# Writing the next graph's probability blocks ahead of the read of the graph at hand, in a graph attention layer

**Trace summary.** One profiled execution on the slowest core, in us unless ns is written; L12 is line 12 of the kernel. 1 busy time (PEld: TensorE's weight loads), 2 busy tenths in 40 slices (PEclk: granted clock), 3 DMA queues, 4 the chain that ended last, 5 costly groups with the idle time before them and its releaser, 6 DMA issues.

```text
span 803.5 us, 19616 instructions
## 1 busy us (share of the span) xinstructions
PE 698.4 (87%) x5820; PEld 600.3 (75%) x5820; DVE 467.1 (58%) x2147; ACT 516.8 (64%) x1560; POOL 456.1 (57%) x508
## 2 busy tenths in 40 slices
PE   4747499898998989899898989999898989989798
PEld 3546469687786968788796968778696878879597
DVE  4563756657475665747565665746566574756330
ACT  3442767667586866768586766758686676858533
POOL 2340665665766566576666566576656657666543
PEclk9857699999999999999999999999999999999999
DMA  8035251634425261533526163442526153341600
GB/s 251 5 87 165 79 160 48 199 88 144 147 85 163 69 207 58 173 118 115 149 83 192 47 198 88 144 147 85 163 69 209 56 174 116 109 152 46 191 27 27
DMA packets 86547, 96.99 MB, mean 121 GB/s; under 512 B 18433, under 2 KB 78081, under 8 KB 86529
## 3 DMA queue, kind: packets, MB, share of 16 engines
q1 hardware_dynamic: 83440, 96.63, 40.0%
q10 hardware_dynamic: 3088, 0.14, 0.3%
HBM read 54.80 MB, written 41.94 MB: 120 GB/s over the span
## 4 chain that ended last, share of the span: by engine, by line
DMA 29%; PE 28%; SPq 14%; ACT 12%; DVE 9%; issue 7%; POOL 1%; ACTq 0%; DVEq 0%; POOLq 0%
DMA blocks_dram<-prob_blocks 21%; PE ps L280 20%; SPq L210 9%; ACT prob L553 8%; DMA pT<-blocks_dram 7%; DVE prob L720 3%; DVE prob_blocks L737 2%; PE ps L338 2%; SPq L203 2%; ACT L553 2%; SPq L217 2%; PE ps L351 1%; ACT kT L541 1%; DMA g2c<-in_L_gnn_ln_g 1%; PE ps L386 1%
## 5 line engine op out<-in xcount | busy, mean ns | idle before, releaser
L553 ACT ACTIVATE prob<-prob,row_min 128x128 f32<-128x128 f32 x512 | 197.9, 392 | 5.4 <-DVE row_min L720 5.2
L978 POOL TENSOR_TENSOR h_lo<-prob,h_hi 128x512 fp32r<-128x512 f32 x128 | 162.6, 1292 | 63.3 <-ACT h_hi L571 62.5
L967 POOL TENSOR_TENSOR prob<-prob,inv_sum 128x512 f32<-128x512 f32 x128 | 131.9, 1042 | 113.6 <-DVE inv_sum L728 111.5
L384 PE MATMUL ps<-w_hi,h_hi 128*128 128x256 f32 x512 | 147.1, 287 | 0.0
L386 PE MATMUL ps<-w_hi,h_lo 128*128 128x256 f32 x512 | 144.2, 282 | 0.1
L385 PE MATMUL ps<-w_lo,h_hi 128*128 128x256 f32 x512 | 144.0, 281 | 0.0
L720 DVE CUSTOM_DVE_ANT_0 prob<-ps,mask 128x128 f32<-128x128 f32 x512 | 112.2, 284 | 39.5 <-PE ps L338 36.8
L280 PE MATMUL ps<-x2T_hi,w_hi 128*128 128x512 f32 x256 | 111.3, 435 | 10.0 <-ACT x2T_hi L535 8.2
L559 ACT CAST oT_hi<-ps 128x256 fp32r<-128x256 f32 x64 | 23.9, 374 | 128.6 <-PE ps L351 128.6
L280 PE MATMUL ps<-x2T_hi,w_lo 128*128 128x512 f32 x256 | 101.7, 397 | 0.0
L566 ACT ACTIVATE prob<-ps,ff_bias 128x512 f32<-128x512 f32 x128 | 88.3, 690 | 18.2 <-PE ps L280 17.6
(11 more groups left out here) (85 smaller groups left out, 1429.5 us busy)
## 6 DMA issues: line engine op xcount, KB each, us to landing
blocks_dram<-prob_blocks SPq DMA_DIRECT2D x256, 128.0 KB, 3.0
pT<-blocks_dram SPq DMA_DIRECT2D x64, 512.0 KB, 3.8
x_in<-in_x SPq DMA_DIRECT2D x16, 512.0 KB, 3.6
x_res<-in_x SPq DMA_DIRECT2D x32, 256.0 KB, 3.5
out<-y_out SPq DMA_DIRECT2D x64, 128.0 KB, 3.6
pT<-in_L_gnn_W SPq DMA_DIRECT2D x2, 1024.0 KB, 10.0
adj_in<-in_adj SPq DMA_DIRECT2D x16, 64.0 KB, 3.2
stage_a<-in_L_gnn_Wq SPq DMA_DIRECT2D x1, 256.0 KB, 5.8
```

Source lines behind the costliest of these rows:

```text
L384: pe.matmul(ps[:, bank, 0:H], h_hi[:, f, rows], w2_hi[:, f, :], start=(f == 0), stop=False)
L553: last = act.activation(prob[:, j, h, :], prob[:, j, h, :], ACT.Exp, bias=row_min[:, j, h:h + 1], scale=-1.0, accum_out=row_sum[:, j, h:h ...
L967: nc.gpsimd.tensor_tensor(prob[:, j, hs, :], prob[:, j, hs, :], inv_sum[:, j, hs].unsqueeze(2).broadcast_to([P, R, S]), ALU.mult).then_inc ...
L978: nc.gpsimd.tensor_tensor(h_lo[:, f, :], h_f32[:, f, :], h_hi[:, f, :], ALU.subtract).then_inc(h_lo_ok, 1)
```

**Timings so far.**

| what | value |
|---|---|
| time, median of 3 runs (lowest to highest) | 804.53 us (802.94 to 804.67) |
| the profiled execution's own time, its span | 805.26 us, 803.5 us |
| PE busy | 698.4 us, 87% of the span |
| DVE, ACT, POOL busy | 58%, 64%, 57% |
| chain that ended last | DMA 29%, PE 28%, SPq 14%, ACT 12%, DVE 9%, issue 7% |
| of it the four block writes | 21% DMA, 9% SPq (L210) |
| of it the read into pT | 7% |
| attend, L351: PE idle ahead of it | 50.2 us, 50.0 of them for the read into pT |
| block writes, issue to landing (median) | 3.0 us |
| read into pT, issue to landing (median) | 3.8 us |
| DMA engines busy for the queue of these transfers | 40% of 16 engines' span |

**Reference program.**

```python
nx = _layernorm(x, ln1_g, ln1_b)
q, k, v = (nx @ Wq + bq), (nx @ Wk + bk), (nx @ Wv + bv)      # each as (B, S, HEADS, HEAD_DIM)
scores = jnp.einsum('bqhd,bkhd->bhqk', q, k) / np.sqrt(HEAD_DIM)
scores = jnp.where(adj_mask[:, None, :, :], scores, NEG)
attn = jax.nn.softmax(scores, axis=-1)
out = jnp.einsum('bhqk,bkhd->bqhd', attn, v).reshape(B, S, H)
x = x + out @ Wo + bo
nx = _layernorm(x, ln2_g, ln2_b)
return x + jax.nn.gelu(nx @ W1 + b1, approximate=False) @ W2 + b2
```

**Change tried.**

`turn_probs` is split in two. `send_blocks(j)` waits for the transposed squares and issues the four writes; `fetch_probs(j)` waits for their landing and for the previous reader of `pT[j]`, and issues the read. The writes of graph j+1 are now issued ahead of the read of graph j; in the loop the stores of graphs 2 and 3 come after both last reads. The number and the size of the transfers are unchanged: four writes and one read per graph. The other engines' programs are unchanged.

```diff
-            def turn_probs(i, j, blocks, attended):
+            def send_blocks(j, blocks):
 
                 hold_for(sp, blocks_ok, blocks, sp_passed)
-                wait(sp, pe_pv, attended)
                 for a in range(R):
                     sp.dma_start(blocks_dram[j, :, :, a, :].rearrange("b k f -> k b f"),
                                  prob_blocks[a * D:(a + 1) * D, j % 2, :, :, :].rearrange("k b h q -> k b (h q)")
                                  ).then_inc(blocks_out[j], 16)
-                wait(sp, blocks_out[j], i * 64 + 64)
+
+            def fetch_probs(i, j, attended):
+
+                hold_for(sp, blocks_out[j], i * 64 + 64, sp_passed)
+                wait(sp, pe_pv, attended)
...
+            send_blocks(0, 1)
             for j in range(G):
-                turn_probs(0, j, 0 * G + j + 1, 0 * G - G + j + 1)
+                if j < 3:
+                    send_blocks(j + 1, j + 2)
+                fetch_probs(0, j, j - G + 1)
...
-                turn_probs(i + 1, 0, i * G + G + 1, i * G + 1)
+                send_blocks(0, i * G + G + 1)
+                send_blocks(1, i * G + G + 2)
+                fetch_probs(i + 1, 0, i * G + 1)
                 store(i - 1, 0, behind[0])
-                turn_probs(i + 1, 1, i * G + G + 2, i * G + 2)
+                send_blocks(2, i * G + G + 3)
+                fetch_probs(i + 1, 1, i * G + 2)
                 store(i - 1, 1, behind[1])
-                turn_probs(i + 1, 2, i * G + G + 3, i * G + 3)
+                send_blocks(3, i * G + G + 4)
+                fetch_probs(i + 1, 2, i * G + 3)
+                fetch_probs(i + 1, 3, i * G + 4)
                 store(i - 1, 2, behind[2])
-                turn_probs(i + 1, 3, i * G + G + 4, i * G + 4)
                 store(i - 1, 3, behind[3])
```

More of the change, by code:

```diff
@@ L240, in _ @@
             load_x_res(1, 1, G + 2)
+            send_blocks(0, G + 1)
             for j in range(G):
-                turn_probs(1, j, 1 * G + j + 1, 1 * G - G + j + 1)
+                if j < 3:
+                    send_blocks(j + 1, G + j + 2)
+                fetch_probs(1, j, j + 1)
             with sp.Fori(1, NG - 2) as i:
@@ L260, in _ @@
             load_x_res(last, 1, last * G + 2)
+            send_blocks(0, last * G + 1)
             for j in range(G):
-                turn_probs(last, j, last * G + j + 1, last * G - G + j + 1)
+                if j < 3:
+                    send_blocks(j + 1, last * G + j + 2)
+                fetch_probs(last, j, last * G - G + j + 1)
                 store(last - 2, j, (last - 2) * G + j)
```

**Forecast.** TensorE was taken as bound by reads of the turned probabilities where the change acts. Waits saved, 2.5 us, less 2.1 us at attend 0 gave 0.4 us over 15 turns, 6 us, plus perhaps 0.5 us: 798 us, range 791 to 806.

**Effect.** About level: a run takes 0.44% less time than it did.

The changed kernel took 801.77 us (median of 14 runs, 798.3 to 802.77) against 804.75 us of the kernel before (median of 14, 802.94 to 806.25). The ratio is 0.9956, with a 95% interval of 0.9943 to 0.9969: 3 us faster. The profiled execution took 802.67 us, with a span of 800.8 us (before 803.5).

A forecast was written before the change was run, and what follows sets the result against it.

The forecast's parts named there:

- 15 turns of 0.4 us each: Groups' turns: each reaches attend 3 0.4 us sooner, over 15 turns 6 us.
- the last group, priced at 0.4 us like any turn: Last group's attends: no separate forecast, only the 0.4 us a turn applied over 15 turns.
- the waits ahead of attends 2 and 3 go: TensorE's later attends: waits of 1.27 and 1.12 us, and the small one at attend 3, go; 2.5 us a turn.
- attend 0 moves back: Start of attend 0: read 0 stands behind graph 1's writes, so attend 0 comes 2.1 us later.
- the further 0.4 us for sharing the DMA engines: Read 0: with graph 1's writes still in flight, it lands perhaps 0.4 us later, beyond its 1.7 us later issue.
- the prediction's way to the other side: Read 0 lands 1 us later than counted, turn 0.6 us longer, kernel about 813 us; slower by over 0.2% given 0.22.
- The step that failed: Read 1 at attend 1: issued about 424.7 instead of 424.24, lands near 429.0, as TensorE gets there.
- 2.5 - 2.1 = +0.4 us a turn: Sum at attend 3: 2.5 us of waits gone, less attend 0's 2.1 us delay, is 0.4 us a turn sooner.
- The opening: Opening group, attends following each other with no MLP between: may give half a microsecond more.

**Why the prediction had the time in its range by luck, and where the gain comes from.**

The main cause of the 3 us: the kernel is faster because of its last group of four graphs, where the new order brings TensorE's four attends (the products of probabilities and values, one a graph; attend j waits for read j, which brings the turned probabilities of graph j) from 18.3 to 14.3 us from first to last, of which some 1.5 us is given back by a later start of the first. With the new order in that group alone the kernel took 798.45 us against 801.65 us before (ratio 0.9955, 0.9935 to 0.9975). In the loop the change loses: with the new order there alone it took 804.14 us against 800.64 us (1.0043, 1.0023 to 1.0063). The two nearly cancel: run again on another chip, the whole change took 800.91 us against 801.65 us (0.9984, 0.9967 to 1.0002). Why the first comparison found 3 us is settled only in part. In its two traces the last group gave 4.0 us less about 1.5, group 1 gave 1.3 us, the 13 turns of the loop took back 2.2 us, and 1.0 us lies ahead of attend 0 of group 1, where it isn't shown to come from the change.

The prediction said 798 us, some 6.5 us faster, with 6 of them from 15 turns of 0.4 us each. That 801.77 us lies in its range is luck: the turns lost time, and the last group, priced at 0.4 us like any turn, made up for it.

- Said: the waits ahead of attends 2 and 3 go. They went. Attend 1 to 2 fell from 5.56 to 4.27 us, attend 2 to 3 from 5.47 to 5.14 us, together 1.62 us a turn.
- Said: attend 0 moves back, since read 0 is issued behind the writes of graph 1. Put at 2.1 us; it cost 1.65 us (from attend 3 to the next attend 0, 29.25 to 30.90 us). The read's issue came 1.7 us later relative to its own writes, as counted; the further 0.4 us for sharing the DMA engines wasn't there, as it took 3.8 us to land. So the prediction's way to the other side, read 0 delayed by a further 1 us among the writes, didn't happen either; it was the next read that was delayed.
- The step that failed: the prediction let read 1 land as TensorE gets to attend 1, 4.4 us behind attend 0, so that attend 1's wait of 1.27 us would go. Attend 1 stayed 5.82 us behind attend 0. Read 1 was issued 0.5 us after attend 0 started, but took 5.4 us to land (5.3 us in the median turn), because the writes of graphs 2 and 3, issued from 2 us ahead of it to 3 us after it, share the engines with it: these were busy 0.99 of the stretch between the two attends, at 278 GB/s, against 0.66 and 202 GB/s before. Halving the bytes and packets of these writes, at the same places, brought attend 1 to 4.3 to 4.6 us behind attend 0 in 11 of 13 turns, and the turn from 46.1 to 44.9 us. The prediction allowed 0.5 us for the sharing on read 1; it was 1.4 us (5.3 against 3.9 us, medians). With half of these writes gone read 1 took 3.9 us again. In the sum, 2.5 - 2.1 = +0.4 us a turn became 1.62 - 1.65 - 0.14 = -0.17 us, a turn of 46.13 us instead of 45.96.
- Not foreseen: TensorE's clock. In every second turn of the first trace, and in seven of 13 in the repeat, the granted clock fell behind attend 0's longer wait, to 0.71 on average from attend 0 to attend 1, which lies between the two levels of 1.2 and 2.4 GHz; the matmuls that take 4.34 us at the full clock then took 5.8 to 5.9. In the changed kernel this was hidden, since read 1 landed no earlier. It isn't an accident of the profiled executions: over the whole execution the granted clock averaged 0.947 to 0.959 in all 34 runs with the changed kernel's loop, and 0.961 to 0.972 in the 38 runs of the kernel before that stood beside 20 of them. Where read 0 was put ahead of the writes of graph 1, the 2.6 us wait moved to attend 1, nothing hid the slow stretch behind it, and the kernel took 812.5 us against 800.64. The Trainium skill, "TensorE: Matmul & The Clock Gate", section "HAM oscillation — how this bites in real kernels", describes this pattern, a wait for data that brings the clock down so that the next stretch starts slow. The trace agrees in kind: the fall follows a wait for a DMA, in this kernel six times in 13 turns.
- Not foreseen: the last group. It was counted as one more turn of 0.4 us; it gave about 2.4 us net, 4.0 less the 1.6 us of the later attend 0. There the old order had a 2.61 us wait at attend 2 and a clock of 0.71 behind it, 5.80 us for work of 4.3, and the new order took both away (in its trace the clock fell behind attend 0 instead, 0.70 up to attend 1, where read 1 was still on its way for most of the 5.8 us). Not all of the 4.0 us is sure to come back each time: where the last group kept the old order and the loop had the new one, its four attends stood 16.97 us from first to last instead of 18.34. The clock stayed up there, which made 0.7 us from attend 2 to attend 3, and the waits ahead of attends 1 and 2 were 0.7 us shorter in sum.
- The opening was said to give perhaps 0.5 us. The times don't settle it, but the traces point to at least as much. Up to the first attend there is no clear line between the orders (the profiles vary by 2 us). From attend 0 of group 0 to attend 0 of group 1 it took 33.2 to 33.4 us in three profiles with the old order in the opening groups; with the new one it took 33.4 us in two and 31.6 to 31.7 us in three. Group 1's four attends stood 15.6 to 16.1 us from first to last with the old order and 14.5 to 15.3 us with the new one.

The Trainium skill, "DMA: Bandwidth & Descriptors", section "Issuing engines are not separate DMA queues", says that DMAs started by ScalarE, SyncE or GpSimd run on the same 16 DMA engines and interleave. All of these transfers come from SP, so its point on several issuers isn't tested here; what the traces show of interleaving is read 1 at a median of 5.3 us among the writes of graphs 2 and 3 and of 3.9 us when half of their bytes and packets were gone.

**What to carry to other kernels.**

Issuing a transfer earlier doesn't only help its own reader: it can stand in front of, or beside, the one that is needed next. Look at the DMA share in the stretch ahead of the wait that will be the last one, and count how much is moved there, not only issue times. A pipeline's steady turn and its last round can have different limits, so price both, and where they differ, use the new order in the one that gains: here the last group alone did as well as the whole change.

**What was unexpected of the hardware.**

After waits of TensorE of 1.9 to 3.1 us for a read, the granted clock fell in the stretch behind them in some turns and not in others, with the same instructions: in the changed kernel strictly every second turn in one profile (waits of 2.1 to 2.6 us) and seven of 13 turns in the other, ten of 13 where the wait stood at attend 1, two of 13 where read 1 came in time. The length of the wait doesn't settle it: where it stood at attend 1, the clock fell behind one of 1.88 us and not behind one of 2.58 us. It cost 1.5 us each time, where nothing else was waited for. What decides it is left open. A 512 KB read took 3.9 us from issue to landing (median of read 1) in the kernel before, with one graph's writes issued beside it, 5.3 us with two graphs' writes beside it, and 3.9 us when those two were halved.
